# MLP stage of a Mamba and MLP kernel: two or four items in flight, a loop or 48 unrolled slots, remainders on VectorE or GpSimd

**Trace summary.** The page is one execution under the profiler, slowest core; times in us unless marked ns, Lnnn a source line. Parts: engine busy times, 40 slices in busy tenths (PEclk is TensorE's granted clock), DMA queues, the critical chain, the costliest instruction groups (busy, mean ns, idle before and its releaser), DMA issues. The chain is left out here.

```text
span 2081.9 us, 37447 instructions
## 1 busy us (share of the span) xinstructions
PE 1865.5 (90%) x12544; PEld 1385.4 (67%) x12544; DVE 1577.4 (76%) x3503; ACT 1260.9 (61%) x2237; POOL 943.5 (45%) x840
## 2 busy tenths in 40 slices
PE   5899999999999999999999999999856888888887
PEld 4566666666676677776766677766645676666665
DVE  4777888787788867877778777787547878888885
ACT  3666667666666757776677677677403444444443
POOL 2566566666656555554555565455501111111110
PEclk9999999999999999999999999999967999999999
DMA  3011111111111111111121111110031111011100
GB/s 134 21 37 36 37 53 47 40 35 35 35 35 52 49 36 37 41 37 37 35 64 36 40 35 35 35 51 30 16 101 41 61 58 33 30 60 60 60 21 20
DMA packets 87250, 91.68 MB, mean 44 GB/s; under 512 B 4928, under 2 KB 82448, under 8 KB 87184
## 3 DMA queue, kind: packets, MB, share of 16 engines
q1 hardware_dynamic: 79360, 79.46, 11.8%
q10 hardware_dynamic: 7824, 11.37, 2.2%
HBM read 57.26 MB, written 25.17 MB: 40 GB/s over the span
## 5 line engine op out<-in xcount | busy, mean ns | idle before, releaser
L852 POOL TENSOR_TENSOR L_xc<-L_xpad,L_vec 128x512 f32<-128x512 f32 x160 | 166.1, 1038 | 320.2 <-ACT L_xpad L650 320.2
L1595 POOL TENSOR_TENSOR M_rstd<-M_var,M_power 128x4 f32<-128x4 f32 x64 | 71.3, 1115 | 461.4 <-DVE M_var L156 461.4
L374 PE MATMUL L_front<-L_uhi,L_whi 128*128 128x512 f32 x576 | 250.5, 435 | 10.3 <-DVE L_xc L1065 7.0
L1077 DVE TENSOR_TENSOR L_m<-L_dbank,L_gm 128x512 f32<-128x512 f32 x256 | 172.9, 686 | 101.5 <-ACT L_dbank L690 101.5
L1553 ACT ACTIVATE M_nrm<-M_lin,M_shift,M_rstd 128x256 f32<-128x256 f32 x192 | 92.7, 563 | 242.5 <-POOL M_shift L1603 242.5
L844 POOL TENSOR_TENSOR L_yg<-L_yg,L_sz 128x512 f32<-128x512 f32 x128 | 165.3, 1291 | 162.0 <-DVE L_yg L1092 160.8
L522 PE MATMUL L_mix<-L_wo,L_yg 128*128 128x256 f32 x1024 | 235.0, 383 | 2.6 <-POOL L_yg L844 2.6
L374 PE MATMUL L_front<-L_uhi,L_wlo 128*128 128x512 f32 x576 | 229.8, 399 | 0.0
L374 PE MATMUL L_front<-L_ulo,L_whi 128*128 128x512 f32 x576 | 229.7, 399 | 0.0
L522 PEld LDWEIGHTS L_mix<-L_wo,L_yg 128*128 128x128 f32 x1024 | 191.8, 192 | 27.5 <-POOL L_yg L844 2.8
L650 ACT ACTIVATE L_xpad<-L_front,L_pbias 128x512 f32<-128x512 f32 x160 | 110.1, 689 | 154.2 <-PE L_front L374 154.2
(11 more groups left out here) (176 smaller groups left out, 4797.6 us busy)
## 6 DMA issues: line engine op xcount, KB each, us to landing
h<-L_hres SPq DMA_DIRECT2D x32, 512.0 KB, 3.0
L_hin<-in_x SPq DMA_DIRECT2D x16, 512.0 KB, 4.6
L_hres<-in_x SPq DMA_DIRECT2D x16, 512.0 KB, 3.8
L_cc<-L_xc ACTq DMA_DIRECT2D x64, 128.0 KB, 2.3
L_hin<-h SPq DMA_DIRECT2D x16, 512.0 KB, 4.6
L_hres<-h SPq DMA_DIRECT2D x16, 512.0 KB, 3.8
M_hin<-h SPq DMA_DIRECT2D x16, 512.0 KB, 3.8
M_xin<-in_x SPq DMA_DIRECT2D x16, 512.0 KB, 4.6
```

The source lines that it names most:

```text
L374: last = nc.tensor.matmul(to[:, :], ww[:, kd, tile * P:(tile + 1) * P], a[:, kd, :], start=i == 0, stop=i == len(passes) - 1)
L852: nc.gpsimd.tensor_tensor(xc[p][:, q, :].rearrange("p (b i) -> p b i", b=NB), xpad[:, q, :, 0:P], vector(layer, "conv_w", q * TAPS, 1).uns ...
L1077: nc.vector.tensor_tensor(m[:, b, 4 * half:4 * half + 4, :], dbank[half][:, :].rearrange("p (h i) -> p h i", i=P), gm[:, b, :].unsqueeze(1 ...
```

**Old kernel.**

| what | value |
|---|---|
| time, median of three | 2084.46 us |
| the profiled execution's own time | 2084.11 us |
| its span | 2081.9 us |
| mean granted TensorE clock | 0.966 |
| MLP slots, first product to the end | 1573.5 to 2081.9 us |
| in 1573 to 2082 us: PE busy | 425.7 us |
| DVE busy | 404.1 us |
| ACT busy | 240.5 us |
| POOL busy | 77.7 us |
| granted clock in four stretches from 1573 to 2060 us | 0.92, 0.92, 0.96, 0.98 |

**Task.**

```python
x1 = x + mamba(layernorm(x))
h = layernorm(x1)                       # no gamma, no beta
for blk in range(3):
    y = linear(h, W[2*blk]) + b[2*blk]  # W = dequantised 256x256 + low-rank part
    y = layernorm(y) * gamma[blk] + beta[blk]
    y = gelu(y)                         # exact form
    h = linear(y, W[2*blk+1]) + b[2*blk+1] + h
out = x1 + h
```

**Patch.** Four items are in flight (`UNITS = 4`), each with two PSUM banks that serve products and transposes in turn; the buffers of rounded parts and remainders of h and g are one pair, `ahi` and `alo`. The input sum stays in `hin` (two buffers an item) and the output is added into it, so the copy `x1` and the buffer `outb` go. `normed` shares `xin`. The remainders of h and g are taken on GpSimd. The slots are written out, with no loop; each engine runs one `step(n)` for each n.

```diff
+UNITS = 4
+SLOTS = ITEMS * BLOCKS
...
-            for s in range(2):
-                load(sp, 0, s)
+            for t in range(UNITS):
+                load(sp, t)
...
-        x1, normed = (sb(n, [P, NB, DM]) for n in ("x1", "normed"))
-        nrm, outb = sb("nrm", [P, NB, DM]), sb("outb", [P, NB, DM])
-        hhi, hlo = sb("hhi", [P, KD, W], F32R), sb("hlo", [P, KD, W], F32R)
-        ghi, glo = sb("ghi", [P, KD, W], F32R), sb("glo", [P, KD, W], F32R)
+        normed = xin
+        ahi, alo = sb("ahi", [P, KD, W], F32R), sb("alo", [P, KD, W], F32R)
...
-        turn = [[ctx.enter_context(nc.psum_tensor(f"M_turn{s}{i}", [P, 512], F32)) for i in range(2)] for s in range(2)]
+        lin = [[ctx.enter_context(nc.psum_tensor(f"M_lin{u}{i}", [P, 512], F32)) for i in range(2)] for u in range(UNITS)]
...
         def _(pe):
...
+            def turn_normed(n):
+                u = n % UNITS
+                pe.wait_ge(b_normed, NB * n + NB)
+                for kd in range(KD):
+                    for b in range(NB):
+                        last = nc.tensor.transpose(lin[u][kd][:, b * P:(b + 1) * P], nrm[u][:, b, kd * P:(kd + 1) * P], ident[:, :])
+                    last.then_inc(b_turned, 1)
...
+            def step(n):
+                turn_in(n + 1)
+                second_linear(n - 2, 0)
+                turn_normed(n - 1)
+                second_linear(n - 2, 1)
+                first_linear(n + 1, 0)
+                turn_out(n - 2, 0)
+                turn_out(n - 2, 1)
+                first_linear(n + 1, 1)
+            for n in range(-8, SLOTS + 8):
+                step(n)
...
         def _(act):
...
+            def step(n):
+                normalise(n - 2, 0)
+                normalise(n - 2, 1)
+                normalise(n - 2, 2)
+                copy_in(n, 0)
+                normalise(n - 2, 3)
+                copy_in(n, 1)
+                gelu(n - 2, 0)
+                round_g(n - 2, 0)
+                gelu(n - 2, 1)
+                round_g(n - 2, 1)
...
         def _(pool):
...
+            def rest_h(n, kd):
+                u = n % UNITS
+                pool.wait_ge(h_hi, 2 * n + kd + 1)
+                nc.gpsimd.tensor_tensor(alo[u][:, kd, :], hT[u][:, kd, :], ahi[u][:, kd, :].bitcast(F32), ALU.subtract).then_inc(h_lo, 1)
+            def rest_g(n, kd):
+                u = n % UNITS
+                pool.wait_ge(g_hi, 2 * n + kd + 1)
+                nc.gpsimd.tensor_tensor(alo[u][:, kd, :], g[u][:, kd, :], ahi[u][:, kd, :].bitcast(F32), ALU.subtract).then_inc(g_lo, 1)
+            def step(n):
+                rest_g(n - 2, 0)
+                rest_g(n - 2, 1)
+                rest_h(n + 1, 0)
+                rest_h(n + 1, 1)
+                scale_in(n + 2)
+                block_scale(n)
...
         def _(dve):
...
+            def step(n):
+                block_moments(n - 1)
+                add_h(n - 3, 0)
+                norm_in(n + 1)
+                in_stats(n + 2, 0)
+                add_h(n - 3, 1)
+                add_x(n + 7)
+                in_stats(n + 2, 1)
+                add_out(n - 3, 0)
+                add_out(n - 3, 1)
+                in_stats(n + 2, 2)
+                in_stats(n + 2, 3)
+                block_stats(n, 0)
+                in_moments(n + 2)
+                block_stats(n, 1)
+                round_h(n + 1, 0)
+                block_stats(n, 2)
+                block_stats(n, 3)
+                round_h(n + 1, 1)
```

More of the change, by code:

```diff
@@ L145, in moments, with combine @@
         nc.vector.bn_stats(stats[:, b, :], tiles[b]).then_inc(s_stats, 1)
+    combine(nc, dve, stats, mom, var, s_stats, s_mom, s_var, n, sign, factor, eps)
+def combine(nc, dve, stats, mom, var, s_stats, s_mom, s_var, n, sign=1, factor=1.0, eps=EPS):
+    at = {name: mom[:, i, :] for i, name in enumerate(MOMENTS)}
     dve.wait_ge(s_stats, NB * n + NB)
@@ L1259, in mlp, with load @@
         power = sb("power", [P, NB])
[L1261 to L1266, removed]
+        hin = [[sb(f"hin{u}_{p}", [P, NB, DM]) for p in range(2)] for u in range(UNITS)]
+        xin = [sb(f"xin{u}", [P, NB, DM]) for u in range(UNITS)]
+        h_in = [nc.alloc_semaphore(name=f"M_h_in{u}") for u in range(UNITS)]
+        def load(sp, t):
+            round_, u = divmod(t, UNITS)
+            for to, of in ((hin[u][round_ % 2], h), (xin[u], x)):
+                sp.dma_start(to[:, :, :], item_tokens(of, t // GROUPS, t % GROUPS)).then_inc(h_in[u], 16)
         prepare_mlp(nc, w, locals())
@@ L1386, in sb @@
         def sb(name, shape, dt=F32):
-            return [ctx.enter_context(nc.sbuf_tensor(f"M_{name}{s}", shape, dt)) for s in range(2)]
+            return [ctx.enter_context(nc.sbuf_tensor(f"M_{name}{u}", shape, dt)) for u in range(UNITS)]
         def sem(name):
             return nc.alloc_semaphore(name=f"M_{name}")
-        x1, normed = (sb(n, [P, NB, DM]) for n in ("x1", "normed"))
-        nrm, outb = sb("nrm", [P, NB, DM]), sb("outb", [P, NB, DM])
-        hT, g = sb("hT", [P, KD, W]), sb("g", [P, KD, W])
-        hhi, hlo = sb("hhi", [P, KD, W], F32R), sb("hlo", [P, KD, W], F32R)
-        ghi, glo = sb("ghi", [P, KD, W], F32R), sb("glo", [P, KD, W], F32R)
+        normed = xin
+        nrm, hT, g = sb("nrm", [P, NB, DM]), sb("hT", [P, KD, W]), sb("g", [P, KD, W])
+        ahi, alo = sb("ahi", [P, KD, W], F32R), sb("alo", [P, KD, W], F32R)
         stats, var, rstd, shift = (sb(n, [P, NB, c]) for n, c in (("stats", 6), ("var", 1), ("rstd", 1), ("shift", 1)))
@@ L1412, in mlp_items, with block_of, item_of, held @@
         second_done, h_added = sem("second_done"), sem("h_added")
-        x_saved = sem("x_saved")
         out_turned, out_added = sem("out_turned"), sem("out_added")
[L1415 to L1432, removed]
+        stored = [sem(f"stored{u}") for u in range(UNITS)]
+        LAST = BLOCKS - 1
+        def block_of(n):
+            return n % (UNITS * BLOCKS) // UNITS
+        def item_of(n):
+            return n // (UNITS * BLOCKS) * UNITS + n % UNITS
+        def held(n, u):
+            return hin[u][n // (UNITS * BLOCKS) % 2]
+        def runs(n, m=None):
+            return 0 <= n < SLOTS and m in (None, block_of(n))
         block = ctx.enter_context(nc.Block())
@@ L1437, in _ @@
         def _(sp):
[L1438 to L1458, removed]
+            def load_item(n):
+                if not runs(n, 0):
+                    return
+                t, u = item_of(n), n % UNITS
+                sp.wait_ge(in_turned, 2 * (t - UNITS + 1))
+                wait(sp, stored[u], 16 * (t // UNITS - 1))
+                load(sp, t)
+            def store(n):
+                if not runs(n, LAST):
+                    return
+                t, u = item_of(n), n % UNITS
+                sp.wait_ge(out_added, 2 * t + 2)
+                sp.dma_start(item_tokens(out, t // GROUPS, t % GROUPS), held(n, u)[:, :, :]).then_inc(stored[u], 16)
@@ L1460, in _, with turn_in @@
+            def step(n):
+                if n >= UNITS:
+                    load_item(n + 8)
+                store(n - 4)
+            for n in range(0, SLOTS + 6):
+                step(n)
+            for u in range(UNITS):
+                sp.wait_ge(stored[u], 16 * ITEMS // UNITS)
         @block.tensor
         def _(pe):
[L1462 to L1465, removed]
+            def turn_in(n):
+                if not runs(n, 0):
+                    return
+                t, u = item_of(n), n % UNITS
+                pe.wait_ge(n0_done, t + 1)
+                wait(pe, out_added, 2 * (t - UNITS + 1))
@@ L1466, in turn_in, with first_linear @@
                 for kd in range(KD):
                     for b in range(NB):
-                        last = nc.tensor.transpose(turn[s][kd][:, b * P:(b + 1) * P], normed[s][:, b, kd * P:(kd + 1) * P], ident[:, :])
+                        last = nc.tensor.transpose(lin[u][kd][:, b * P:(b + 1) * P], normed[u][:, b, kd * P:(kd + 1) * P], ident[:, :])
                     last.then_inc(in_turned, 1)
[L1471 to L1477, removed]
+            def first_linear(n, half):
+                if not runs(n):
+                    return
+                u, m = n % UNITS, block_of(n)
+                if half == 0:
+                    pe.wait_ge(h_lo, 2 * n + 2)
+                for b in (2 * half, 2 * half + 1):
+                    to = lin[u][half][:, (b % 2) * DM:(b % 2 + 1) * DM]
@@ L1478, in first_linear @@
                     nc.tensor.matmul(to, rowsel[:, :], bias3[:, m, :], start=True, stop=False, skip_group_check=True)
-                    passes = [(kd, a, ww) for kd in range(KD) for a, ww in ((hhi, whi), (hhi, wlo), (hlo, whi))]
+                    passes = [(kd, a, ww) for kd in range(KD) for a, ww in ((ahi, whi), (ahi, wlo), (alo, whi))]
                     for j, (kd, a, ww) in enumerate(passes):
-                        last = nc.tensor.matmul(to, a[s][:, kd, b * P:(b + 1) * P], ww[:, 2 * m, kd, :],
```

(240 more changed lines are left out.)

51 lines of the change are left out of this document (removed).

**Forecast.** TensorE was taken to bound the MLP stage: 357 us of work plus 35 us of turning is 392, about 408 at the granted clock, with 15 and 8 more 431 instead of 508; hence 2007 us, between 1975 and 2045.

**Outcome.** The kernel now needs 3.4% less time.

The kernel after takes 2013.8 us (2011.51 to 2017.48) against 2085.4 us before, both medians of four runs: a ratio of 0.9656, 95% interval 0.9616 to 0.9696, so 3.4% faster. The profiled execution has a span of 2009.7 us, and its first MLP product starts at 1571.99 us. The slots of the MLP stage take 437.7 us instead of 508.4 us: all but about 1.5 us of the gain is in them.

A forecast was written before the change was run, and what follows sets the result against it.

The forecast's parts named there:

- a few us: MLP stage: loads of four items ahead instead of two, and 48 unrolled slots instead of a loop, may give this back.
- The change moves those 123 us to GpSimd; VectorE keeps about 281 us, 5.9 us a slot: MLP stage: the remainders of h and g, 61.1 + 62.0 us, leave VectorE for GpSimd.
- The longer GpSimd steps should be hidden: MLP stage: four slots of 8 us are enough for one item's chain, about 19 us, hiding GpSimd's longer steps.
- The way to 2095 us: MLP stage: subtractions over 2 us each, GpSimd's queue over 10.4 us a slot, both products held up; slower had chance 0.03.
- TensorE's work stays and becomes the bound: MLP stage: TensorE's unchanged products and transposes set the pace at 7.4 us a slot, 357 us.
- Two terms of the sum: MLP stage: TensorE's 7.4 us a slot, 357 us; and a granted clock of 0.92 to 0.98, turning 392 into about 408 us.
- the other terms: MLP stage: 35 us of turning in and out, some 15 us filling and draining, some 8 us for slots where work meets.

**Why the prediction was right about the time and wrong about a part of the way.**

The forecast was 2007 us, 77 us less than before. The result is 2013.8 us, 71.6 us less. The direction and the size held, but the change was read as an offload that makes TensorE the bound, and that is not what brought the time.

**The main cause is the four items in flight, with slots written out and in a new order.** With the remainders left on VectorE, this arrangement alone takes 1996.7 us against 2081.4 us for the kernel before beside it: 84.7 us less, more than the full change brought. VectorE's work in the stage is nearly unchanged (388.7 against 404.1 us busy, 1164 against 1165 instructions); what goes is its idle time, 36 instead of 105 us, and TensorE's. Writing out the slots of the two-item kernel, with nothing else changed, brings 10.8 us (2070.6 us); the forecast had named this as "a few us" and left it out of its sum. The number of items in flight was not tried apart from the new order of steps and the dropped copy of x, so the other 74 us belong to these together, if the two parts simply add.

**"The change moves those 123 us to GpSimd; VectorE keeps about 281 us, 5.9 us a slot": this step failed.** The 123 us of subtractions left VectorE, and it was still busy for 392 us. With GpSimd's subtractions cut to 8 columns the same instructions took it 287 us, which is what the step had in mind. The other 105 us are waits in which a VectorE operation with its operands in SBUF stands behind a running subtraction of GpSimd: the cast of h takes 902 instead of 419 ns, a 4-element product 829 instead of 155 ns, while the addition with one operand in PSUM stays at 744 ns. The Trainium skill (SBUF — State Buffer, "Who interferes with whom") says that VectorE and GpSimd share one pair of SBUF ports as an exclusive lock: a VectorE instruction with two SBUF inputs, or a copy or cast in a two-port mode, contends with a GpSimd instruction that reads SBUF, and the one that starts first holds the other up for its whole length. The trace agrees for the cast and for `tensor_tensor`, to the end of the single instruction, and in both directions: a subtraction of GpSimd that started 0.09 us behind an SBUF addition of VectorE took 2.27 us instead of 1.26. The Trainium skill (Perfetto Trace Analysis, "Optimizing Scalar/DVE Operations") warns that moving operations between those two "might not help". Here it did worse: with four items in flight it cost about 17 us (2013.8 against 1996.7 us; the ratios to the kernel before are 0.9656 and 0.958, and their intervals just do not touch), with two in flight 113 us (2194.7 against 2081.4 us).

**"The longer GpSimd steps should be hidden": failed as well.** Full-length subtractions cost 53 us over the 8-column ones (2013.8 against 1960.6 us). A subtraction was taken at 1.04 us from the Mamba stage's operation of the same shape; it took 1.26 us at the least and 1.31 to 1.42 us on the mean, and GpSimd was busy for 328.7 us, 6.8 us a slot and not 5.8. The loss has two places. In the slots in which the output of one item and the input of the next meet, VectorE has no slack: 10.8 against 9.1 us. In the others, which lose about as much in all, the remainder of g comes late, and TensorE waits for it in front of the second product, 20.8 us in 32 waits (0.9 us with the cut subtractions, 8.5 us with the remainders on VectorE). The way to 2095 us that the forecast named, subtractions of over 2 us each and a GpSimd queue of over 10.4 us a slot, did not come about: only those behind a long addition of VectorE took over 2 us. (Four times 2 us and the other 1.6 us make 9.6; 10.4 needs 2.2 us each.)

**"TensorE's work stays and becomes the bound": half.** TensorE is busy for 382 of 437 us, VectorE for 392. In slots with an item's input and output VectorE sets the pace, and TensorE waits 19.8 us in all for `add_h`, the addition of h on VectorE, before turning the output. TensorE is the bound only where GpSimd's subtractions are cut to 8 columns (370.6 of 386 us busy).

**Two terms of the sum were too large and hid the loss.** The slot's TensorE work was put at 7.44 us, 357 us in all. The kernel with GpSimd's subtractions cut to 8 columns needs 7.0 us in slots without input or output, 336 us in all, so 21 us were too much. Most of it is the eight transposes, put at 1.1 us from their busy time, which overlaps the next product's: from the first of them to that product's start it is 0.79 us (1727.28 to 1728.07 us in that kernel's timeline). And 16 us were added for a granted clock of 0.96, read from the kernel before. But the low clock goes with the waits: from 1640 to 2060 us in the kernel before, ten stretches run at half the clock, and eight of them start within 1.5 us of the end of a wait of TensorE of over 2 us (there are 13 such waits). One of them follows the 2.3 us for which TensorE had stood idle before 1824.5 us. Rows of the timeline of the kernel before, and of its windows (granted clock is the last but two):

```profile
1824.51 0.28 PE L1478 MATMUL M_lin<-M_bias,M_rowsel 96*128 96x256 bf16 x1 [2.32 <-DVE M_hlo L1646]
...
1825.36 0.28 PE L1478 MATMUL M_lin<-M_bias,M_rowsel 96*128 96x256 bf16 x1
...
1826.68 0.44 PE L1478 MATMUL M_lin<-M_bias,M_rowsel 96*128 96x256 bf16 x1
...
1828.20 0.44 PE L1478 MATMUL M_lin<-M_bias,M_rowsel 96*128 96x256 bf16 x1
```

```profile
1824.00:1826.00 2.00, 1.49 (x11) 1.44 (x12) 1.66 (x3) 2.00 (x4) 0.00 (x0) 0.89 0.54 191
1826.00:1828.00 2.00, 2.00 (x12) 1.91 (x10) 0.76 (x2) 0.00 (x0) 0.00 (x0) 0.50 0.17 50
```

(The next wait of 2.2 us, before 1837.4 us, left it at 1.00.) From 1825.4 us a quarter of the first linear takes 1.3 to 1.5 us instead of 0.85 us, at 1.2 GHz instead of 2.4. In the kernel after, whose waits from 1640 to 1990 us are at most 1.54 us, the clock stays at 1.00 there (0.99 over the stage). With the remainders left on VectorE it is 0.98 from 1640 to 1980 us: three of its waits of TensorE, each of 1.8 us, are followed by stretches at half the clock. Product work sized at the clock of a kernel that waits long is sized too long for one that doesn't.

Together: the stage was forecast at 431 us. Less 21 and 16 us, and less 8 us for the other terms (turning in and out, filling, draining and crowded slots were put at 35 + 23 = 58 us; with the cut subtractions the stage takes 386.2 us, which leaves 50 for them beside the 336), it is 386 us. The 51.5 us that the full-length subtractions add to the stage, which the forecast had put at nothing, make it the measured 437.7 us. That the total came within 7 us of the forecast was luck: 45 us too much in these terms against 51.5 us too little in that one.

**What to carry to other kernels.**

When two engines each wait for the other in turn, ask first for more independent items in flight: it removes idle time without moving work, and here, together with a new order of steps and written-out slots, it was the whole gain. Before moving two-operand work in SBUF from VectorE to GpSimd, count not only GpSimd's own time but its whole length again as a possible wait for each VectorE operation of the kinds that were held up here (the cast from SBUF to SBUF, and `tensor_tensor` with both operands in SBUF), and the length of those as a possible wait for GpSimd; in the trace such waits look like busy time, so compare the mean duration of operations that the change left alone. Do not carry the granted clock of a waiting kernel over to one that should wait less.

**What the runs showed of the hardware.**

- A 4-element `tensor_tensor` on VectorE can take 1.26 us instead of 0.16 us while GpSimd subtracts a 128x512 tile, and the excess is recorded as the instruction's own duration.
- The delay depends on the kind of operation: the moments taken from SBUF (`bn_stats`, 417 ns with GpSimd's subtractions, 411 before) and `add_h` (744 against 748 ns) were not touched. An f32 `tensor_tensor` over 128x1024 went from 1.22 to 1.70 us on the mean in the kernel after, and to 2.29 us with two items in flight and the subtractions on GpSimd. There a `tensor_scalar` over 128x256 from SBUF to SBUF went from 406 to 780 ns too; in the kernel after it stayed at 411 ns.
- GpSimd is held up as well: its subtraction of 128x512, 1.26 us at the least, took 2.25 to 2.27 us when it started during such an addition over 128x1024.
- A wait of 2.3 us was followed by 3.6 us at 1.2 GHz (1825.4 to 1829.0 us) in the kernel before, while the next one, of 2.2 us, 13 us later, was not. With four items in flight and the remainders on VectorE, three waits of 1.8 us were followed by such a stretch.
